# Four-layer attention and expert kernel: rounded tokens in two banks, first up products ahead of router and residual

**Profiler page.** The page is one execution under the profiler, slowest core; times in us unless marked ns, Lnnn a source line. Parts: engine busy times, 40 slices in busy tenths (PEclk is TensorE's granted clock), DMA queues, the critical chain, the costliest instruction groups (busy, mean ns, idle before and its releaser), DMA issues.

```text
span 157.6 us, 2942 instructions; the slowest of 8 cores (155.5 to 157.6 us)
## 1 busy us (share of the span) xinstructions
PE 148.4 (94%) x1065; PEld 119.6 (76%) x1065; DVE 106.8 (68%) x287; ACT 87.3 (55%) x159; POOL 33.4 (21%) x35
## 2 busy tenths in 40 slices
PE   7639999999999999999999999999999999899993
PEld 6524457587887988889957887888889977578992
DVE  0428955885769958729948799799448946655641
ACT  3006344459997976299693393765288422262630
POOL 2510304120139981000010100000000001315910
PEclk9987999999999999999999999999999999999999
DMA  5699999999998700039992039999999753000000
GB/s 100 180 270 325 292 204 313 343 310 338 300 317 292 278 21 4 0 100 324 287 282 111 0 137 279 282 290 313 331 346 342 273 157 123 6 0 0 0 0 33
DMA packets 9715, 31.13 MB, mean 198 GB/s; under 512 B 1499, under 2 KB 3558, under 8 KB 8166
## 3 DMA queue, kind: packets, MB, share of 16 engines
q1 hardware_dynamic: 9558, 30.96, 63.1%
q10 hardware_dynamic: 144, 0.00, 0.0%
HBM read 30.82 MB, written 0.13 MB: 196 GB/s over the span
## 4 chain that ended last, share of the span: by engine, by line
PE 81%; DVE 7%; DMA 5%; issue 2%; ACT 1%; SPq 1%; POOL 0%; DVEq 0%; ACTq 0%
PE ps L705 19%; PE ps L736 16%; PE ps L625 7%; PE ps L576 6%; DMA ct<-ctx_t 5%; PE ps L715 5%; PE ps L588 4%; PE ps L824 3%; PE ps L841 3%; PE ps L730 2%; PE ps L797 2%; PE ps L553 2%; PE ps L560 2%; PE ps L639 1%; DVE low_ring L1360 1%
## 5 line engine op out<-in xcount | busy, mean ns | idle before, releaser
L959 ACT ACTIVATE high_ring<-up_ring 128x1024 fp32r<-128x1024 f32 (+3 forms) x30 | 27.7, 974 | 7.3 <-DMA up_ring<-w_in 7.3
L736 PE MATMUL ps<-down_ring,ht 128*128 128x256 f32 (+2 forms) x116 | 27.8, 381 | 0.0
L1360 DVE TENSOR_TENSOR low_ring<-up_ring,high_ring 128x1024 fp32r<-128x1024 f32 (+2 forms) x24 | 26.2, 1129 | 0.0
L506 POOL TENSOR_TENSOR rstd<-var_eps,mhalf 128x1 f32<-128x1 f32 x8 | 4.7, 590 | 91.0 <-DVE var_eps L1213 80.9
L705 PE MATMUL ps<-high_ring,xt_h 128*128 128x512 f32 (+3 forms) x60 | 23.9, 400 | 0.0
L736 PEld LDWEIGHTS ps<-down_ring,ht 128*128 128x128 f32 (+2 forms) x116 | 20.7, 190 | 2.5 <-issue 0.3
L705 PE MATMUL ps<-low_ring,xt_h 128*128 128x512 f32 (+3 forms) x60 | 22.3, 373 | 0.0
L1057 ACT ACTIVATE s_act<-ps,rstd 128x512 f32<-128x512 f32 (+5 forms) x18 | 10.8, 601 | 13.0 <-PE ps L705 9.9
L705 PE MATMUL ps<-high_ring,xt_l 128*128 128x512 f32 (+3 forms) x60 | 17.4, 372 | 0.0
L524 POOL TENSOR_TENSOR low_ring<-up_ring,high_ring 128x1024 fp32r<-128x1024 f32 (+1 forms) x6 | 12.6, 2146 | 3.7 <-issue 3.7
L705 PEld LDWEIGHTS ps<-high_ring,xt_h 128*128 128x128 f32 x60 | 11.3, 189 | 1.6
(11 more groups left out here) (226 smaller groups left out, 250.6 us busy)
## 6 DMA issues: line engine op xcount, KB each, us to landing
up_ring<-w_in SPq DMA_DIRECT2D x11, 1024.0 KB, 10.5
down_ring<-w_in SPq DMA_DIRECT2D x12, 512.0 KB, 11.9
down_ring<-w_in SPq DMA_DIRECT2D x4, 384.0 KB, 11.4
up_ring<-w_in SPq DMA_DIRECT2D x2, 768.0 KB, 13.4
ct<-ctx_t SPq DMA_DIRECT2D x2, 512.0 KB, 7.4
cn<-ctx_n SPq DMA_DIRECT2D x1, 1024.0 KB, 13.7
up_ring<-w_in SPq DMA_DIRECT2D x2, 512.0 KB, 16.8
rest_w<-rest_in SPq DMA_DIRECT2D x1, 1024.0 KB, 19.5
```

Of the source, the lines that this page charges most:

```text
L736: last = pe.matmul(ps[:, Y_BANK, 0:D], ht[0:size, g % 2, a:a + P], down_ring[0:size, slot, c * D:(c + 1) * D], start=first and c == 0, sto ...
L959: return act.activation(dst, src, ACT.Copy)
L1360: last = dve.tensor_tensor(low_halves(g, a, b), weights(g, a, b), highs(g, a, b).bitcast(F32), ALU.subtract)
```

**Old kernel.**

| | before |
|---|---|
| median of 3 runs | 159.16 us (159.09 to 159.94) |
| profiled execution, span of the slowest core | 157.6 us (cores 155.5 to 157.6) |
| PE busy | 148.4 us, 94% of the span |
| DVE busy | 106.8 us, 68% |
| ACT busy | 87.3 us, 55% |
| POOL busy | 33.4 us, 21% |
| chain that ended last | PE 81%, DVE 7%, DMA 5%, issue 2% |

**Reference program.**

```python
def _L1_ffn_ref(hidden_states, gate_w, w1, w3, w2, sw1, sw3, sw2):
    x = hidden_states.reshape(-1, H)
    logits = x @ gate_w.T                        # router
    scores = jax.nn.softmax(logits, axis=-1)
    topk_w, topk_idx = jax.lax.top_k(scores, K)
    topk_w = topk_w / jnp.sum(topk_w, axis=-1, keepdims=True)
    h = jnp.einsum('th,ehi->eti', x, w1)         # up products, two matrices
    g = jnp.einsum('th,ehi->eti', x, w3)
    y_all = jnp.einsum('eti,eih->eth', jax.nn.silu(h) * g, w2)
    ...
    shared = jax.nn.silu(x @ sw1) * (x @ sw3) @ sw2
    return (y + shared).reshape(hidden_states.shape)
...
x = x + _L0_xattn_ref(_layernorm(x, axis=-1), ...)
x = x + _L0_ffn_ref(_layernorm(x, axis=-1), ...)
...
x = x + _L3_ffn_ref(_layernorm(x, axis=-1), ...)
```

**Modification.** In layers 2 to 4 the rounded tokens are turned into two banks instead of one, each half ahead of its plain turn and with its own signal, and ScalarE copies them by halves. The first group's up products get an order of their own: both matrices with the first half, then the router, then the second half, then the low parts of the tokens. The residual follows the first group instead of going ahead of the router. In layers 3 and 4 VectorE takes the statistics of the tokens ahead of its copies. The warm-up matmul behind the turn in layer 4 goes.

```diff
--- before.py
+++ after.py
@@ -100,7 +100,7 @@
 
 WARM_START = 6
 WARM_TURN = [0, 0, 2, 0, 1, 1, 0, 1]
-WARM_TURNED = [5, 0, 1, 0, 1, 0, 0, 1]
+WARM_TURNED = [5, 0, 1, 0, 1, 0, 0, 0]
 WARM_QUERIES, WARM_WEIGHTS = 1, 2
 
 
@@ -415,7 +415,7 @@
 
         GATE_BANK, UP_BANK, HT_BANK, Y_BANK, X_BANK = 0, 2, 4, 6, 7
         Q_BANKS, AV_BANKS, Z_BANKS, O_BANKS = [2, 5], [5, 3], [0, 3], [4, 7]
-        TOKEN_BANKS = [UP_BANK, X_BANK]
+        TOKEN_BANKS, HALF_BANKS = [UP_BANK, X_BANK], [HT_BANK, HT_BANK + 1]
         HEAD_BANKS, TURN_BANKS, OUT_BANK = [2, 5], [5, 3], 1
         READ_BANKS, READ_CUTS = [GATE_BANK, Y_BANK], [0, P, D + 1]
         V3_BANKS, VALUE_BANKS = [1, 3, 1, 4], [4, 7]
@@ -557,13 +557,10 @@
                 for k in range(K):
                     half = xn[:, k * P:(k + 1) * P]
                     pe.wait_ge(xn_ready, 2 * block + k + 1)
+                    if block in SPLIT_BLOCKS:
+                        pe.transpose(ps[:, HALF_BANKS[k], 0:P], half, ident[:, :]).then_inc(xth_ps, 1)
                     pe.transpose(ps[:, TOKEN_BANKS[k], 0:P], half, ident[:, :]).then_inc(xt_ps[k], 1)
-                    if block in SPLIT_BLOCKS:
-
-                        last = pe.transpose(ps[:, HT_BANK, k * P:(k + 1) * P], half, ident[:, :])
-                if block in SPLIT_BLOCKS:
-                    last.then_inc(xth_ps, 1)
-                stay_busy(WARM_TURNED[block], bank=HT_BANK + 1 if block == 3 else UP_BANK + 1)
+                stay_busy(WARM_TURNED[block], bank=UP_BANK + 1)
 
             def tokens(block, k):
 
@@ -699,10 +696,42 @@
                 for m in range(2):
                     dst = ps[:, (GATE_BANK, UP_BANK)[m] + g % 2, 0:group.width]
                     for p, (k, src, half) in enumerate(parts):
-                        if g in BASE and m == 0 and src is xt_l:
-                            pe.wait_ge(xl_ready, BASE.index(g))
                         a = (m * K + k) * group.width
                         last = pe.matmul(dst, src[:, k, :], half(g, a, a + group.width), start=p == 0, stop=p == len(parts) - 1)
+                last.then_inc(up_ps, 1)
+
+            def route(n):
+                project(ps[:, HT_BANK + 1, 0:FFN[n].gate_rows], lambda k: router(n, k), lambda k: tokens(2 * n + 1, k)).then_inc(lg_ps, 1)
+
+            def first_up(n):
+
+                g, group = BASE[n], GROUPS[BASE[n]]
+                pe.wait_ge(h_ready, g - 1)
+                pe.wait_ge(wup_hi, high_parts(g, 1))
+                if g in POOL_SPLIT:
+                    pe.wait_ge(wup_rest, pool_lows(g))
+                else:
+                    pe.wait_ge(wup_lo, lows(g))
+
+                def product(k, m, src, half, stop=False):
+                    a = (m * K + k) * group.width
+                    return pe.matmul(ps[:, (GATE_BANK, UP_BANK)[m] + g % 2, 0:group.width], src[:, k, :], half(g, a, a + group.width),
+                                     start=k == 0 and src is xt_h and half is highs, stop=stop)
+
+                for k in range(K):
+                    pe.wait_ge(xh_ready, 2 * (n - 1) + k + 1)
+                    for m in range(2):
+                        if k == 0 and m == 1:
+                            pe.wait_ge(xt_ready[0], xt_count(2 * n + 1))
+                        product(k, m, xt_h, highs)
+                        product(k, m, xt_h, low_halves)
+                    if k == 0:
+                        pe.wait_ge(xh_ready, 2 * n)
+                        route(n)
+                pe.wait_ge(xl_ready, n)
+                for m in range(2):
+                    for k in range(K):
+                        last = product(k, m, xt_l, highs, stop=k == K - 1)
                 last.then_inc(up_ps, 1)
 
             def hidden_turn(g):
@@ -742,19 +771,20 @@
                 if n == 2:
                     pe.wait_ge(v3_ready, 3)
                 turn(2 * n + 1)
-                if n < 2:
-                    residual(2 * n + 1)
-                if n == 2:
-                    centred_residual(5, D)
                 if n == 0:
+                    residual(1)
                     pe.wait_ge(ld_gates, 16)
-                project(ps[:, HT_BANK + 1, 0:f.gate_rows], lambda k: router(n, k), lambda k: tokens(2 * n + 1, k)).then_inc(lg_ps, 1)
-                if n:
-                    pe.wait_ge(xh_ready, n)
+                    route(0)
                 for i in range(count + 2):
                     if n == 1 and i == 1:
                         pe.wait_ge(v3_ready, 2)
-                    if i < count:
+                    if n and i == 0:
+                        first_up(n)
+                        if n == 1:
+                            residual(3)
+                        if n == 2:
+                            centred_residual(5, D)
+                    elif i < count:
                         up(g0 + i)
                     if 1 <= i <= count:
                         hidden_turn(g0 + i - 1)
@@ -1029,8 +1059,9 @@
             def experts(n):
                 f, count, g0 = FFN[n], len(FFN[n].groups), BASE[n]
                 if n:
-                    act.wait_ge(xth_ps, n)
-                    copy(xt_h[:, :, :].rearrange("p k t -> p (k t)"), ps[:, HT_BANK, 0:D]).then_inc(xh_ready, 1)
+                    for k in range(K):
+                        act.wait_ge(xth_ps, 2 * (n - 1) + k + 1)
+                        copy(xt_h[:, k, :], ps[:, HALF_BANKS[k], 0:P]).then_inc(xh_ready, 1)
                 if n == 1:
                     values3(0)
                     values3(1)
@@ -1219,8 +1250,8 @@
                     dve.tensor_copy(own(qd[:, k, :]), ps[:, banks[k], 0:P].rearrange("p (b t) -> p b t", t=SQ)).then_inc(
                         qd_ready[k], 1)
 
-            def turned(block):
-                for k in range(K):
+            def turned(block, halves=range(K)):
+                for k in halves:
                     dve.wait_ge(xt_ps[k], block + 1)
                     dve.tensor_copy(xt[:, k, :], ps[:, TOKEN_BANKS[k], 0:P]).then_inc(xt_ready[k], 1)
 
@@ -1365,12 +1396,18 @@
                 count, g0 = len(FFN[n].groups), BASE[n]
                 if n < 2:
                     norm(2 * n + 1)
-                turned(2 * n + 1)
-                if n >= 2:
-                    moments(xn[:, 0:D])
+                    turned(2 * n + 1)
+                else:
+                    dve.wait_ge(xn_ready, 2 * (2 * n + 1) + 2)
+                    found = step(dve.bn_stats(stat[:, 0:6], xn[:, 0:D]))
+                    turned(2 * n + 1, halves=[0])
+                    dve.wait_ge(dve_step, found)
+                    found = step(dve.bn_aggr(mv[:, :], stat[:, 0:6]))
+                    turned(2 * n + 1, halves=[1])
+                    dve.wait_ge(dve_step, found)
                     dve.tensor_scalar(var_eps[:, :], mv[:, 1:2], LN_EPS, None, ALU.add).then_inc(mv_ready, 1)
                 if n:
-                    dve.wait_ge(xh_ready, n)
+                    dve.wait_ge(xh_ready, 2 * n)
                     for k in range(K):
                         dve.wait_ge(xt_ready[k], xt_count(2 * n + 1))
                     dve.tensor_tensor(xt_l[:, :, :].rearrange("p k t -> p (k t)"), xt[:, :, :].rearrange("p k t -> p (k t)"),
```

**Forecast.** TensorE was taken to bound the kernel from layer 2 on. Idle time of 0.2 + 0.14 + 0.35, about 0.7 us slower with a little absorbed later, gave 159.7 us, between 158.8 and 160.5.

**After the run.** Run time went up by 0.66%.

The changed kernel takes 160.53 us (median of 20 runs, 159.77 to 162.56). The kernel before, over as many runs, takes 159.97 us (158.54 to 161.68); its first three had given 159.16 us. The ratio is 1.0066, 95% interval 1.0043 to 1.0089: slower by 1.06 us, between 0.69 and 1.42 us. The ratio compares the fast runs alone and leaves out those that a slower state lengthened (four of the twenty here), so it is not the ratio of the two medians, which lie 0.56 us apart.

The account below looks back on a forecast made before the run.

Parts of the forecast that it names:

- the time ends on the slower side: Whole kernel: no product removed, idle time added at three layer starts; about 0.7 us slower, chance 0.30 for over 0.5%.
- Layer 2, forecast 0.2 us idle: Layer 2 start: first up product waits for the first half's copy until 61.62 us, leaving TensorE 0.2 us idle.
- Layer 3, forecast 0.14 us slower: Layer 3 start: the same sum from 86.17 gives 86.80 against a free engine at 86.66, about 0.14 us.
- The premise that TensorE bounds everything from layer 2 on: From layer 2 on: TensorE busy 94% of the span, its matmuls nearly all of the chain that ended last.
- Layer 4, forecast 0.35 us slower: Layer 4 start: ScalarE's weight copies last until 140.19, first product at 140.5; router no longer fills from 140.14, losing 0.35 us.
- statistics and warm-up cost nothing there: Layer 4: the removed warm-up lay in idle time; statistics ahead of copies bring rstd forward, but nothing on TensorE waits for it.
- a little of 0.7 us would be absorbed: Later in the kernel: a little of the summed loss of about 0.7 us was expected to be absorbed.
- The outcome called likeliest: Whole kernel: a time within 0.5% of the kernel before, given chance 0.57.
- The time itself: Whole kernel: predicted 159.7 us, between 158.8 and 160.5.
- The way to the other side: Layers 2 and 3: up products 0.6 us earlier gain up to 1.2 us, giving 158.0; faster by over 0.5%: chance 0.13.

**Why the prediction was right in its direction and wrong in its size.**

The main cause: the change moves work that TensorE could do at once behind products that have to wait for a copy, and TensorE sets the pace there. (Times of a layer are counted from the first turn of its tokens to that of the next layer's, and in layer 4 to the last down products.) The residual needs no copied token. Moved behind the first group it leaves TensorE idle for 0.29 us in layer 2, and still takes its 0.43 us later. With the residual alone put back, layer 2 fell from 25.65 to 25.28 us (25.24 before the change); with the residual alone moved in the kernel before, it rose from 25.24 to 25.58. In layer 4 the token copies queue behind 2.0 us of ScalarE's weight copies, before as after. Before, the router, which needs only the plain tokens, ran in that wait; now it stands behind first up products that need those copies, and TensorE idles 0.59 us, where before only a warm-up of 0.22 us filled time. The second half's new bank is also that of the router's logits, so the router itself now needs ScalarE's copy first. With the weight copies moved behind as well, layer 4 fell from 15.34 to 15.01 us (15.00 before), and the three layers together were back at 93.44 us against 93.41 before and 94.19 in the changed kernel.

Point by point:

- That the time ends on the slower side, since no product goes and idle time comes in at the starts of the layers: right. Measured ratio 1.0066 (1.0043 to 1.0089).
- Layer 2, forecast 0.2 us idle: mis-sized. The layer grew by 0.41. Between the first turn and the first up product I had counted turn, copy and 0.1 us of signals, 0.70 us in all. It took 0.79, as the signals took 0.18 (0.04 ahead of the copy and 0.14 behind it); no run shows the 0.1. So the engine idled 0.29 us, and one product more had a slot of 0.24 us instead of 0.16, its weights loading only as it starts.
- Layer 3, forecast 0.14 us slower: wrong in both steps. The start lost 0.36, and the layer as a whole 0.01. The sum was off in itself: turn (0.27), copy and signals from 86.17 give 86.82 us, not 86.80, and the idle time measured 0.23. The premise that TensorE bounds everything from layer 2 on failed here: in the kernel before, it waited 0.24 us for VectorE's second hidden product, and being late at the start it no longer did. In the changed kernel VectorE also ends that product 10.04 us behind the layer's first turn instead of 10.21; but with the residual alone moved it ends at 10.21, and TensorE, late by the same move, does not wait either. That took up 0.22 us of the 0.36. Of the rest, about 0.08 went in the group behind, where the wait had also made the turn 0.06 us longer. The last 0.05 of the median come from the next three groups, each 0.03 us shorter on four of the eight cores; why stays open.
- Layer 4, forecast 0.35 us slower because ScalarE's weight copies end late: right, 0.38, and in its mechanism too: the first product was put at 1.12 us behind the first turn and came at 1.13. Taking that wait away gave the time back. That statistics and warm-up cost nothing there was right as well: both changes were still in that kernel.
- That a little of 0.7 us would be absorbed: layer 3 absorbed its whole 0.36. But the little was taken off from a sum whose layer 2 was too small, and left 0.54 us net. The trace holds 0.78 and the timing 1.06 (0.69 to 1.42). That the sum of 0.7 lies so near to 0.78 is luck: layer 2 was put 0.2 us too low and layer 3 0.13 too high. The outcome called likeliest, within 0.5%, was therefore wrong, if narrowly: the interval begins at 0.43%. The 0.28 us between trace and timing have no place in the three layers; they lie inside the interval.
- The time itself, 159.7 us and at most 160.5, stood on the 159.16 us of three runs. Twenty runs of the same kernel have their median at 159.97. From there even the forecast difference gives 160.51, while 159.16 with any of the measured differences (0.56 us between the medians, 0.78, 1.06) stays at 160.22 or below. So the step that put 160.53 outside the range was its base: I put almost no width on a median of three whose runs already spread over 0.85 us.
- The way to the other side, up to 1.2 us faster if the first up products came 0.6 us earlier in layers 2 and 3: they did come earlier, by 0.51 us in layer 2 (0.79 behind the first turn instead of 1.30) and 0.56 in layer 3 (0.73 instead of 1.29), and layer 2 was 0.41 us longer, layer 3 no shorter. What stood ahead of them was work, and it had to be done later.

Another rival, that banks and copies by halves cost the time by themselves, fell for layer 2: with both still in and the residual back, 25.28 us. For layer 4 it has a part, as the second bank is that of the router's logits: with residual and router both ahead again and the banks kept, layer 4 took 15.46 us, and the router waited for ScalarE's copy. I had expected 15.1 to 15.25 there, with the statistics as the cause; they delay VectorE's plain copies as well, and the two were not told apart.

The Trainium skill ("Perfetto Trace Analysis", section "Optimizing Scalar/DVE Operations") says that breaking up instructions may let work complete sooner where ScalarE or VectorE leave bubbles on other engines. The trace agrees on the sooner: in layer 2 ScalarE's copy starts 0.37 us behind the first turn instead of 0.69. But before the change there was no bubble in that place for it to close.

**What to carry to other kernels.**

At a start where every engine waits for the one before it, look at what the bounding engine does in the wait, not at when its main work begins: work that needs nothing belongs in the gap. Bringing the main work forward past it moved the start of layer 2 by 0.51 us and made the layer 0.41 us longer. When an intermediate is given another bank or is copied in another way, follow the copying engine's queue and the bank's next user, for both became waits here. A wait that other work fills costs nothing until that work is moved: layer 4 had it before the change. And take the level of a forecast from as many runs as its width allows: three runs gave a median 0.5% below that of twenty, which was as much as the effect.

**What the runs showed of the hardware.**

- The first product behind a wait, and the first behind the router's short products, take a longer slot than those that follow: 0.23 to 0.24 us against 0.16 for 352 columns (62.28 to 62.52 us in the changed kernel, 62.22 to 62.45 behind the router in the kernel before). Their weights begin to load 0.03 us ahead of them; in the stream behind, the load of 0.19 us is hidden.
- Two copies of 128 columns on ScalarE take 0.44 us back to back (layer 4, from 141.04 us), where one of 256 takes 0.38 (layer 4 before, from 140.12), so halving costs ScalarE 0.06 us. In layer 2 the pair takes 0.50, as its second copy starts only when the second half is turned.
- Cores of one run agree on each stretch within 0.15 us while their spans differ by up to 3.4 us (155.6 to 159.0), so a change of half a per cent could be placed, and undone part by part, in single profiles whose timings had intervals nearly twice as wide.
